# The loops of the attention stage and of the depthwise stage, written out on every engine

## The chip, the cores and the metric

The kernel runs on one core of a Trainium2 chip. The core has five engines that each run their own stream of instructions: TensorE (PE, matmuls), VectorE (DVE), ScalarE (ACT), GpSimd (POOL) and SyncE (SP, which issues most DMA transfers). They meet through semaphores. The metric is the device time of one execution in microseconds; the time before is the median of three runs.

## The reference

The input x is 4 images of 128 channels by 96 by 96 pixels, float32. Two layers are added to it, each after a group normalisation over 32 groups.

The first layer is an attention in windows with a local branch:

```python
local = bn2(conv1x1(x, w_local2)) + bn1(conv3x3(x, w_local1))
q, k, v = split(conv1x1(x, w_qkv))            # 16 heads of 8, windows of 8 x 8 pixels
attn = softmax(q @ k.T * dh ** -0.5 + bias)   # 64 x 64 for each window and head
out = attn @ v
out = avgpool(out, 8, 1) + avgpool(out, 1, 8) + local
out = conv1x1(bnp(depthwise_conv8x8(pad(out))), w_pw)
x = x + out
```

The second layer convolves half of the channels with kernels that depend on their means (depthwise, 3 x 3), the other half with a plain 3 x 3 convolution, and joins both by a 1 x 1 convolution.

## The kernel before, in words

The kernel has four stages, one after the other, with a barrier of all engines between them: preparation (weights, normalisation of x, stored as a high and a low float16 part), attention, depthwise, and finish (pointwise convolution and the whole second layer). Nearly all matmuls are done with operands split into a high and a low float16 part, three products for one.

**Attention stage.** The work is cut into 96 units; a unit is one half of a slab of 8 image rows, that is 6 windows of 64 pixels, with all heads. Four units make a turn (`STEP = 4`), and there are 24 turns (`TURNS = UNITS // STEP`). The units are software pipelined: in the step of unit u, TensorE projects keys, queries and values of unit u + 2 (`project`, and the 3 x 3 convolution `local`), computes the scores for the row maxima of unit u + 1 (`max_scores`), the scores of unit u (`scores`), the weighting of the values of units u and u - 1 (`weigh`) and the transposes of results (`turn_maxima`, line 736, once per unit, and `turn_values`). ScalarE takes projections out of PSUM and computes the exponentials, VectorE makes the low parts, the blocked queries and the row maxima, GpSimd the low part of the attention weights and the window order of the input, and SyncE copies keys and queries into blocked layouts, loads slabs and stores results.

The order of the work on each engine is written by hand: a function `unit(t, s)` on PE, ACT, POOL and DVE, and a function `turn(b, j, before)` on SP. Each engine's order is the same in every turn. Turn 0 is written out, since its first units lack what comes before them (`past(count)` is false for a count of zero or less). Turns 1 to 23 are a loop of the program: `pe.Fori(1, TURNS)` at line 835, `act.Fori` at 916, `pool.Fori` at 961, `dve.Fori` at 1061, and on SP two nested loops at lines 649, 651 and 653. In a loop the turn t is a register, so that the value of each wait (as `6 * u + w + 1`) and each address of a DMA that depends on t (`bass.ds`) is computed by register instructions on the engine itself, and the loop ends in a compare-and-branch.

**Depthwise stage.** Here the work is cut into 32 chunks of 4 channels for all images, 4 chunks to a turn (`DEEP = 4`), 8 turns. All five engines call one helper, `steps(engine, step)` at line 1130, which issues a lead-in, turn 0, a loop over turns 1 to 6 (`engine.Fori(1, TURNS - 1)` at line 1136) and the last turn.

**Finish stage.** It has loops as well, at lines 1503 and 1510 on PE and their like on the other engines; these are the same in both kernels.

Of the kernel before, what the change touches and what calls it, by code (L numbers as in the profile page):

```python
# [27 lines left out]
B, C, H, W = 4, 128, 96, 96  # L28
# [6 lines left out]
ROWS = H // WS  # L35
# [44 lines left out]
def build(nc, x, w_qkv, w_local1, bn1_s, bn1_b, w_local2, bn2_s, bn2_b, bands, bnp_s, bnp_b, w_pw,  # L80
          bias_t, bias_n, w_kernel, b_kernel, w_k, b_k, w_static, b_static, w_fuse, b_fuse,
          ident_d, eyes_d, mask_d, negmask_d, pick_d, grp_d, vpool_d, flip_d, out):
    with ExitStack() as top:
# [389 lines left out]
        with ExitStack() as ctx:  # L473
# [97 lines left out]
            def _(sp):  # L571
# [73 lines left out]
                sp.wait_ge(s_blank, 2 * BLANKS)  # L645
                block_keys(1, 1)
                copy_hi_queries(1, 1)
                turn(0, 0, None)
                with sp.Fori(1, ROWS // 2) as j:
                    turn(0, j, (0, j - 1))  # L650
                with sp.Fori(1, B) as b:
                    turn(b, 0, (b - 1, ROWS // 2 - 1))
                    with sp.Fori(1, ROWS // 2) as j:
                        turn(b, j, (b, j - 1))
                store_values(B - 1, ROWS // 2 - 1, 1, UNITS)
                for i in range(2):
                    sp.wait_ge(s_qblk2[i], 32 * (UNITS // 2 + 1 - i))
# [8 lines left out]
            def _(pe):  # L666
# [163 lines left out]
                    max_scores(0, 0, w)  # L830
                pe.wait_ge(s_max, UW)
                turn_maxima()
                for s in range(STEP):
                    unit(0, s)
                with pe.Fori(1, TURNS) as t:
                    for s in range(STEP):
                        unit(t, s)
                for w in range(UW - 2, UW):
# [5 lines left out]
            @block.scalar  # L844
            def _(act):
                def hi_parts(n, s, g):
                    act.wait_ge(s_proj, 7 * n + g + 1)
                    bank_, k = ps_p, s % 4
                    if g < GQ:
                        if past(n - 1):  # L850
                            act.wait_ge(s_p1, 6 * n - 6)
                            act.wait_ge(s_kz[s % 2], 64 * (n // 2))
                            act.wait_ge(s_kblk[s % 2], 16 * HALF * (n // 2))
                        act.activation(k_hi[s % 2][:, g - GK], bank_[:, 0:UN], ACT.Copy, scale=UNSCALE).then_inc(s_hi, 1)  # L854
                    elif g < GV:
                        hh = g - GQ
                        if past(6 * n - 6):
                            act.wait_ge(s_p1, 6 * n - 6)
                        if past(n - 1):
                            act.wait_ge(s_qblk, n - 1)  # L860
                            act.wait_ge(s_q1[s % 2], 16 * (n // 2))
                        act.activation(q_st[s % 2][:, hh], bank_[:, 0:UN], ACT.Copy, scale=QS).then_inc(s_hi, 1)
                    else:
                        if past(6 * n - 18):
                            act.wait_ge(s_av, 6 * n - 18)
                        for hh in range(2):
                            last = act.activation(value_slots(v_hi[k], hh, g), value_cols(bank_, hh), ACT.Copy)  # L867
                        last.then_inc(s_hi, 1)

                def weights(u, w):  # L870

                    act.wait_ge(s_p2, 6 * u + w + 1)
                    back = 6 * u + w + 1 - SLOTS
                    if past(back):
                        act.wait_ge(s_plo, back)
                        act.wait_ge(s_av, back)
                    act.activation(p32[w % SLOTS][:], ps_2[w % 2][:], ACT.Exp)  # L877
                    act.activation(p_hi[w % SLOTS][:], ps_2[w % 2][:], ACT.Exp).then_inc(s_exp, 1)  # L878

                def values_out(t, u, s, g):  # L880

                    i = s // 2 % 2
                    act.wait_ge(s_ot, 2 * u + g + 1)
                    if s % 2 == 0 and g == 0 and past(t):
                        act.wait_ge(s_ost[i], 16 * t)
                    src = ps_1[1][:, 0:3 * PIX].rearrange("p (w r c) -> p w r c", w=3, r=WS)
                    c0 = UC * (s % 2) + 3 * WS * g
                    act.activation(o_t[i][:, :, c0:c0 + 3 * WS].rearrange("p r (w c) -> p w r c", w=3), src,
                                   ACT.Copy).then_inc(s_ote, 1)

                def local_out(t, n, s):
                    act.wait_ge(s_proj, 7 * n + GL + 1)
                    i = (s // 2) % 2
                    if s % 2 == 0 and past(t + s // 4):
                        act.wait_ge(s_lst[i], 16 * (t + s // 4))
                    act.activation(loc[i][:, :, UC * (s % 2):UC * (s % 2) + UC],
                                   ps_l[:, 0:UN].rearrange("p (r c) -> p r c", r=WS), ACT.Identity,
                                   bias=vec(BLOC), scale=UNSCALE).then_inc(s_loc, 1)

                def unit(t, s):  # L900
                    u, n = STEP * t + s, STEP * t + s + 2
                    for w in range(UW):
                        hi_parts(n, s + 2, w)
                        weights(u, w)
                        if w == 3 and past(u):
                            values_out(t, u - 1, s - 1, 1)
                    local_out(t, n, s + 2)
                    values_out(t, u, s, 0)

                for n in range(2):  # L910
                    for g in range(GL):
                        hi_parts(n, n, g)
                    local_out(0, n, n)
                for s in range(STEP):
                    unit(0, s)
                with act.Fori(1, TURNS) as t:
                    for s in range(STEP):
                        unit(t, s)
                values_out(TURNS, UNITS - 1, STEP - 1, 1)

            @block.gpsimd
            def _(pool):
                def window_order(s, part):

                    i = (s // 2) % 2
                    src, dst = ((slab_hi, yw_hi), (slab_lo, yw_lo))[part]
                    pool.tensor_copy(dst[s % 2][:].rearrange("p w (r c) -> p w r c", r=WS), windows(src[i], s)).then_inc(s_yw, 1)

                def lo_weights(u, w):
                    pool.wait_ge(s_exp, 6 * u + w + 1)  # L930
                    if past(6 * u + w + 1 - SLOTS):
                        pool.wait_ge(s_av, 6 * u + w + 1 - SLOTS)
                    pool.tensor_tensor(p_lo[w % SLOTS][:], p32[w % SLOTS][:], p_hi[w % SLOTS][:],  # L933
                                       ALU.subtract).then_inc(s_plo, 1)

                def unit(t, s):
                    u, ahead = STEP * t + s, STEP * t + s + 3
                    if s % 2:
                        pool.wait_ge(s_slab[((s + 3) // 2) % 2], 32 * (t + 1 + (s + 3) // 4))
                    pool.wait_ge(s_proj, 7 * ahead - 8)  # L940
                    lo_weights(u, 0)
                    window_order(s + 3, 0)
                    lo_weights(u, 1)
                    window_order(s + 3, 1)
                    for w in range(2, UW):
                        lo_weights(u, w)

                for slot in range(2):
                    for g in range(2):
                        pool.memset(kz_hi[slot][g][:], 0.0).then_inc(s_blanked, 1)  # L950
                        pool.memset(kz_lo[slot][g][0:PIX], 0.0).then_inc(s_blanked, 1)
                for n in range(3):
                    if n != 1:
                        pool.wait_ge(s_slab[n // 2], 32)
                    if n == 2:
                        pool.wait_ge(s_proj, 7 * n - 8)
                    for part in range(2):
                        window_order(n, part)
                for s in range(STEP):
                    unit(0, s)  # L960
                with pool.Fori(1, TURNS) as t:
                    for s in range(STEP):
                        unit(t, s)

            @block.vector
            def _(dve):
# [89 lines left out]
                for w in range(UW):  # L1056
                    maxima(0, w)
                max_operand(0, 0)
                for s in range(STEP):
                    unit(0, s)  # L1060
                with dve.Fori(1, TURNS) as t:
                    for s in range(STEP):
                        unit(t, s)
                normalise(UNITS - 1, 1)
# [8 lines left out]
        with ExitStack() as ctx:  # L1073
# [56 lines left out]
            def steps(engine, step):  # L1130

                for j in range(1, DEEP):
                    step(-1, j)
                for j in range(DEEP):
                    step(0, j)
                with engine.Fori(1, TURNS - 1) as t:
                    for j in range(DEEP):
                        step(t, j)
                for j in range(DEEP):
                    step(TURNS - 1, j)  # L1140
# [654 lines left out]
```

## Time and profile before

| what | value |
|---|---|
| median of 3 runs | 3022.4 us (3020.78 to 3024.61) |
| profiled execution | 3023.59 us |
| its span, first to last instruction | 3021.8 us |
| mean granted clock of TensorE | 0.967 |
| PE busy | 2640.4 us (87% of the span) |
| DVE busy | 2031.7 us (67%) |
| ACT busy | 1582.7 us (52%) |
| POOL busy | 949.7 us (31%) |

Times are from one profiled execution. An engine's busy time is the union of its instructions; register, branch and semaphore instructions and the issuing of DMAs don't count as busy. In the trace these stand under the engine's sequencer (PEldq, DVEq, SPq and so on). PEld is the loading of weights into TensorE, which overlaps PE's matmuls. The granted clock is the share of its full speed (2.4 GHz) that TensorE was given. In square brackets behind an instruction stands the idle time of its engine just before it, and what ended it; "issue" means that no semaphore in the profile did.

### The profile page before, as it was taken

Reading aid. Unit: us, or ns where it says so; the run is one execution under the profiler, and the core shown is the slowest. Engines: PE = TensorE matmul, PEld = TensorE weight load, DVE = VectorE, ACT = ScalarE, POOL = GpSimd, SP = SyncE. Lnnn points to the kernel's source line nnn. Section 1 sums busy time; section 2 is a strip of 40 time slices with the busy share of each in tenths; the row PEclk is TensorE's granted clock in tenths of the full one; section 3 lists DMA queues with packets and bytes.
Section 4 is the critical chain, followed back from the end, with each engine's and each line's share of the span. In section 5 each row is a group of like instructions: output and inputs, shape, how many; then the busy total and the mean of one; then the engine's idle time right before and its main releaser. Section 6 shows DMA issues by size and latency. Waiting matters only on the chain. (4 is left out here: it accounts for less than half of the span.)

```text
span 3021.8 us, 95566 instructions
## 1 busy us (share of the span) xinstructions
PE 2640.4 (87%) x36631; PEld 1612.0 (53%) x36631; DVE 2031.7 (67%) x3330; ACT 1582.7 (52%) x2916; POOL 949.7 (31%) x890
## 2 busy tenths in 40 slices
PE   1039999999999999999999999986999984999999
PEld 1016666666666566666666666653444441555555
DVE  5747666666666666666666666658999967556451
ACT  4516555555555555556555555554555544334331
POOL 2014444444444444444444444432223213000000
PEclk9989999999999999999999999998999995999999
DMA  6834444444444444444444444448677645333411
GB/s 235 302 117 100 105 105 105 104 105 104 105 104 104 104 104 105 104 105 105 104 105 104 105 104 104 104 120 185 173 175 183 173 145 156 97 129 84 152 44 45
DMA packets 288437, 371.10 MB, mean 123 GB/s; under 512 B 177888, under 2 KB 254624, under 8 KB 287072
## 3 DMA queue, kind: packets, MB, share of 16 engines
q1 hardware_dynamic: 283152, 362.25, 45.6%
q8 instruction: 314, 5.14, 0.7%
q10 hardware_dynamic: 4560, 2.48, 0.4%
q0 software_dynamic: 384, 1.00, 0.1%
q14 instruction: 27, 0.22, 0.0%
HBM read 140.88 MB, written 100.59 MB: 80 GB/s over the span
## 5 line engine op out<-in xcount | busy, mean ns | idle before, releaser
L933 POOL TENSOR_TENSOR p_lo<-p,p_hi 128x512 f16<-128x512 f32 x576 | 670.3, 1164 | 1058.5 <-ACT p_hi L878 964.7
L877 ACT ACTIVATE p<-ps 128x512 f32<-128x512 f32 x576 | 344.1, 597 | 150.2 <-PE ps L761 124.8
L1002 DVE TENSOR_REDUCE mx<-ps 128x8 f32<-128x512 f32 x582 | 390.5, 684 | 24.6 <-PE ps L730 15.2
L878 ACT ACTIVATE p_hi<-ps 128x512 f16<-128x512 f32 x576 | 340.5, 591 | 0.0
L982 DVE TENSOR_TENSOR v_lo<-ps_p,v_hi 64x192 f16<-64x192 f32 x392 | 146.8, 375 | 260.1 <-ACT v_hi L867 256.3
L673 PE MATMUL ps_l<-slab_hi,wl_hi 128*128 128x384 f16 x882 | 302.3, 343 | 0.0
L674 PE MATMUL ps_l<-slab_lo,wl_hi 128*128 128x384 f16 x882 | 294.0, 333 | 0.0
L675 PE MATMUL ps_l<-slab_hi,wl_lo 128*128 128x384 f16 x882 | 293.7, 333 | 0.0
L1488 PE MATMUL ps_c<-z_hi,w_hi 128*128 128x384 f16 (+1 forms) x864 | 282.8, 327 | 11.6 <-DVE z_lo L1680 11.6
L971 DVE SCALAR_TENSOR_TENSOR k_lo<-ps_p,k_hi 64x384 f16<-64x384 f32 x196 | 107.3, 547 | 274.4 <-ACT k_hi L854 274.3
L993 DVE TENSOR_SCALAR qblk<-q_st,mask 128x768 f16<-128x768 f16 x388 | 288.3, 782 | 0.0
L1490 PE MATMUL ps_c<-z_hi,w_lo 128*128 128x384 f16 (+1 forms) x864 | 282.3, 327 | 0.0
L1489 PE MATMUL ps_c<-z_lo,w_hi 128*128 128x384 f16 (+1 forms) x864 | 282.2, 327 | 0.0
L779 PE MATMUL ps_o<-v_lo,p_hi 128*64 128x18 f16 x4608 | 271.1, 178 | 1.8 <-issue 1.8
L779 PE MATMUL ps_o<-v_hi,p_hi 128*64 128x18 f16 x4608 | 271.8, 178 | 0.0
L779 PE MATMUL ps_o<-v_hi,p_lo 128*64 128x18 f16 x4608 | 270.8, 178 | 0.0
L779 PEld LDWEIGHTS ps_o<-v_lo,p_hi 128*64 128x64 f16 x4608 | 232.9, 113 | 53.6 <-issue 6.4
L753 PE MATMUL ps<-shift,pick 128*64 128x512 f16 x1152 | 237.0, 408 | 25.5 <-DVE mx L1002 24.7
L779 PEld LDWEIGHTS ps_o<-v_hi,p_hi 128*64 128x64 f16 x4608 | 242.6, 113 | 21.9
L673 PE MATMUL ps_p<-yw_hi,wqk_hi 128*128 128x384 f16 x392 | 132.8, 339 | 119.4 <-issue 56.4
L779 PEld LDWEIGHTS ps_o<-v_hi,p_lo 128*64 128x64 f16 x4608 | 234.1, 114 | 0.0
L757 PE MATMUL ps<-qblk,kz_hi 128*64 128x256 f16 x2304 | 226.8, 278 | 0.0
(182 smaller groups left out, 5865.4 us busy)
## 6 DMA issues: line engine op xcount, KB each, us to landing
qblk<-qblk SPq DMA_DIRECT2D x194, 384.0 KB, 5.2
kz_hi<-k_hi SPq DMA_DIRECT2D x194, 96.0 KB, 2.0
xb<-in_x SPq DMA_DIRECT2D x4, 4608.0 KB, 15.0
local_d<-loc SPq DMA_DIRECT2D x48, 384.0 KB
attn_d<-o_t SPq DMA_DIRECT2D x48, 384.0 KB, 5.0
o_in<-attn_d SPq DMA_DIRECT2D x128, 144.0 KB, 3.7
l_in<-local_d SPq DMA_DIRECT2D x128, 144.0 KB, 3.8
taps<-in_bands SPq DMA_DIRECT2D x32, 576.0 KB, 5.0
```

The source lines that it names most:

```text
L673: pe.matmul(out, w_hi, m_hi, start=start, stop=False)
L674: pe.matmul(out, w_hi, m_lo, start=False, stop=False)
L675: return pe.matmul(out, w_lo, m_hi, start=False, stop=stop)
L779: mm = pe.matmul(ps_o[g][PIX * par:PIX * par + PIX, at:at + 2 * VC], stat[slot][:, h * PIX:(h + 1) * PIX], mov[k][:, w, h * 2 * VC:(h + 1) ...
L877: act.activation(p32[w % SLOTS][:], ps_2[w % 2][:], ACT.Exp)
L878: act.activation(p_hi[w % SLOTS][:], ps_2[w % 2][:], ACT.Exp).then_inc(s_exp, 1)
L933: pool.tensor_tensor(p_lo[w % SLOTS][:], p32[w % SLOTS][:], p_hi[w % SLOTS][:], ALU.subtract).then_inc(s_plo, 1)
L993: last = dve.tensor_scalar(qblk[s % 2][:, r].rearrange("p i n -> p (i n)"), q_st[s % 2][:].rearrange("p i n -> p (i n)"), mask[:, r:r + 1] ...
L1002: dve.tensor_reduce(mx[:, w * HALF:(w + 1) * HALF], ps_1[w % 2][:].rearrange("p (h j) -> p h j", h=HALF), AX.X, ALU.max).then_inc(s_max, 1)
L1488: pe.matmul(out_, w1_hi[b % 2][:, j, :], hi, start=(j == 0), stop=False)
L1489: pe.matmul(out_, w1_hi[b % 2][:, j, :], lo, start=False, stop=False)
L1490: mm = pe.matmul(out_, w1_lo[b % 2][:, j, :], hi, start=False, stop=(j == TAPS - 1))
```

## The change

Every loop named above is replaced by a loop of Python, which issues the instructions of each turn one after the other when the program is built. The turn is then a number, each wait has a constant value, each DMA a constant address, and there is no register code and no branch. What each engine does, in which order, on which tiles and behind which semaphores, is the same. On SP the two nested loops become one over the 24 turns, where `divmod` gives image and row pair of the turn and of the one before.

```diff
-                turn(0, 0, None)
-                with sp.Fori(1, ROWS // 2) as j:
-                    turn(0, j, (0, j - 1))
-                with sp.Fori(1, B) as b:
-                    turn(b, 0, (b - 1, ROWS // 2 - 1))
-                    with sp.Fori(1, ROWS // 2) as j:
-                        turn(b, j, (b, j - 1))
+                for t in range(TURNS):
+                    turn(*divmod(t, ROWS // 2), divmod(t - 1, ROWS // 2) if t else None)
...
-                for s in range(STEP):
-                    unit(0, s)
-                with pe.Fori(1, TURNS) as t:
+                for t in range(TURNS):
                     for s in range(STEP):
                         unit(t, s)
...
-                with engine.Fori(1, TURNS - 1) as t:
+                for t in range(1, TURNS - 1):
                     for j in range(DEEP):
                         step(t, j)
```

The edit at `pe.Fori` stands in the same form at `act.Fori`, `pool.Fori` and `dve.Fori`.

## Rows read from the trace of the kernel before

**Rows 1.** The page: busy tenths of PE and DVE in 40 slices.

```profile
PE   1039999999999999999999999986999984999999
DVE  5747666666666666666666666658999967556451
```

**Rows 2.** Windows: us, busy per engine (instructions), granted clock, DMA share, GB/s.

```profile
240.00:2025.00 1785.00, 1701.75 (x30019) 1092.77 (x30013) 1217.85 (x2280) 1052.63 (x2185) 768.43 (x760) 0.98 0.43 105
2058.00:2450.00 392.00, 354.73 (x2909) 184.96 (x2898) 368.44 (x356) 224.59 (x319) 113.97 (x30) 0.99 0.70 173
239.60:292.59 52.99, 52.66 (x951) 34.10 (x949) 36.91 (x73) 33.32 (x69) 24.32 (x25) 1.00 0.48 118
386.00:439.50 53.50, 52.75 (x950) 34.10 (x948) 37.63 (x73) 33.23 (x69) 24.32 (x24) 1.00 0.49 122
```

**Rows 3.** Time line of PE, transposes of the maxima: start us, us, instruction.

```profile
239.60 0.29 PE L736 MATMUL ps<-ident,mx 128*48 128x128 f32 x1
...
292.59 0.29 PE L736 MATMUL ps<-ident,mx 128*48 128x128 f32 x1
...
386.02 0.29 PE L736 MATMUL ps<-ident,mx 128*48 128x128 f32 x1
...
439.50 0.29 PE L736 MATMUL ps<-ident,mx 128*48 128x128 f32 x1
461.12 0.29 PE L736 MATMUL ps<-ident,mx 128*48 128x128 f32 x1
...
2025.01 0.29 PE L736 MATMUL ps<-ident,mx 128*48 128x128 f32 x1
```

**Rows 4.** Branches by line: count, duration ns min/median/max, first and last start us.

```profile
L835 PEldq COMPARE_BRANCH  x23: 79/3772/4072, 364.8 to 2025.8; - x23
...
L1061 DVEq COMPARE_BRANCH  x23: 50/56/67, 364.4 to 2025.4; - x23
...
L1136 PEldq COMPARE_BRANCH  x6: 76/210/239, 2169.3 to 2435.9; - x6
```

**Rows 5.** Time line of PE, its first matmul behind one edge.

```profile
444.10 0.50 PE L673 MATMUL ps_p<-yw_hi,wqk_hi 128*128 128x384 f16 x1 [2.20 <-issue]
```

**Rows 6.** Windows of 3.4 us behind two edges.

```profile
443.80:447.20 3.40, 3.10 (x27) 1.68 (x29) 0.63 (x2) 0.86 (x2) 0.00 (x0) 0.50 0.02 5
519.90:523.30 3.40, 3.06 (x47) 1.86 (x48) 1.57 (x4) 1.58 (x3) 0.21 (x1) 1.00 0.02 5
```

**Rows 7.** Time line of PEld in turn 0 and the loop; register code of line 743.

```profile
274.15 0.11 PEld L753 LDWEIGHTS ps<-shift,pick 128*64 128x64 f16 x2 [0.22 <-DVE mx L1002]
...
438.73 0.11 PEld L753 LDWEIGHTS ps<-shift,pick 128*64 128x64 f16 x2 [0.36 <-DVE mx L1002]
...
1856.86 0.11 PEld L779 LDWEIGHTS ps_o<-v_lo,p_hi 128*64 128x64 f16 x1 [0.99 <-issue]
...
L743 PEldq ALU_OP  x92: 32/32/36, 294.9 to 2009.2; - x92
```

**Rows 8.** Instruction queues: attention stage; turn 0 (two rows); the looped turn from 439.5.

```profile
q8 instruction: 284, 4.65, 1.1%
...
q8 instruction: 10, 0.16, 0.9%
q14 instruction: 4, 0.03, 0.1%
...
q8 instruction: 13, 0.21, 1.0%
```

**Rows 9.** Waits of SyncE from 240 to 293 us: total, times, longest.

```profile
SPq L590 <- ACT k_hi L854: 7.9, 3, 3.3
```

**Rows 10.** Time line of DVE, depthwise stage: one instruction per chunk.

```profile
2102.88 0.18 DVE L1315 COPY r_sum<-r_sum 96x16 f32<-96x16 f32 x1
2116.18 0.18 DVE L1315 COPY r_sum<-r_sum 96x16 f32<-96x16 f32 x1
2129.58 0.18 DVE L1315 COPY r_sum<-r_sum 96x16 f32<-96x16 f32 x1
```

More of the change, by code:

```diff
@@ L913, in _ @@
                     local_out(0, n, n)
-                for s in range(STEP):
-                    unit(0, s)
-                with act.Fori(1, TURNS) as t:
+                for t in range(TURNS):
                     for s in range(STEP):
@@ L958, in _ @@
                         window_order(n, part)
-                for s in range(STEP):
-                    unit(0, s)
-                with pool.Fori(1, TURNS) as t:
+                for t in range(TURNS):
                     for s in range(STEP):
@@ L1058, in _ @@
                 max_operand(0, 0)
-                for s in range(STEP):
-                    unit(0, s)
-                with dve.Fori(1, TURNS) as t:
+                for t in range(TURNS):
                     for s in range(STEP):
```

## The prediction

> **What bounds the kernel now.** I read the page first, then the windows of its stages, the time line of TensorE, the branches, and last the instruction queues and SyncE's waits. In the slices TensorE is full from the fourth slice to the twenty-seventh, VectorE full after that [rows 1]. The windows say the same: in the attention stage PE is busy 1701.75 of 1785.00 us, in the depthwise stage 354.73 of 392.00 us against VectorE's 368.44, which is 94% [rows 2]. So the attention stage goes at PE's pace and the depthwise stage at VectorE's. Both finish before the last stage starts, so time saved in either comes off the end.
>
> The attention stage has a marker: one transpose of the row maxima (L736) per unit, 97 in all, and its start is the unit's clock. Turn 0, which is written out already, shows 292.59 - 239.60 = 52.99 us for three units, 17.663 us each. Inside the first full turn of the loop the same three units take 439.50 - 386.02 = 53.48 us, 17.827 us each. The unit that follows, the first of the next turn, takes 461.12 - 439.50 = 21.62 us [rows 3]. So there are two losses: 3.8 us at that edge between two turns, and 0.16 us in each unit.
>
> The edge first. TensorE's branch at L835 lasts 3.8 us in the median (4.07 at most), the other engines' branch at the same edge 0.06 us (VectorE's row) [rows 4]. The branch of the depthwise loop lasts 0.21 us on PE, so length is no property of branches as such; it is this loop's. At the edge PE's next matmul starts at 444.10 us with 2.20 us of idle time before it that no semaphore ended [rows 5]. In the 3.4 us behind this edge PE ran at the lower of its two levels (granted clock 0.50, 1.2 GHz) after standing idle; behind the next edge it kept 1.00 [rows 6]. That is why one edge costs more than another. No other engine holds PE up there: it is PE's own instruction stream that is late.
>
> Then the 0.16 us per unit. The wait before the last score group of a unit, on VectorE's maxima, is 0.22 us in turn 0 and 0.36 us in the loop. That is 0.14 of the 0.16. In the loop each unit computes its wait values in registers: L743 alone is 92 ALU instructions of 32 ns on PE in 92 units, and it is none in turn 0 [rows 7].
>
> **The change, part by part.** TensorE's loop over turns 1 to 23: 22 taken branches go. All 92 units from 292.59 to 2025.01 us take 1732.42 us [rows 3]. Of that, 92 x 17.827 = 1640.1 us are clean units. The rest, 92.3 us, is 22 edges and two places where PE stopped for 0.99 us with nothing to wait for, in straight code (one at 1856.86 us, its like at 498.41) [rows 7]; so 90.3 us is edges, 4.1 us each, branch and slow clock together. With the loop written out there is no target to jump to, and I take edges at nothing. What hides the loading of instructions then is what hides it inside a turn: turn 0 took 10 pages of 16 KB while it ran at its best pace, and a looped turn takes 13, of which some are loaded again behind the jump [rows 8].
>
> The register code goes with the loop on all engines. Nearest row: turn 0 has the same instructions with constants, 17.663 us. 92 x (17.827 - 17.663) = 15.1 us. From both sides: 0, if turn 0 is short for another reason, and 92 x 0.164 = 15.1 us; I take the upper end, because the wait that shrinks in turn 0 is the one that VectorE's register code feeds.
>
> The two stops of 0.99 us look like pages that came late, and straight code keeps that risk. Bounds: none (0 us) to one per turn (24 us). I take two as now, 2.0 us.
>
> ScalarE's, GpSimd's, VectorE's and SyncE's loops over the units: their branches of about 0.06 us lie beside PE's work, worth nothing. What they get instead is code that has to be loaded: in turn 0 they and PE run new code, the other instruction queue brings 4 pages, and PE's units are the shortest of the run [rows 8, 3]. So I cost this at nothing; PE's work hides it. If that cover were gone, VectorE would be late first, since it feeds the wait of 0.22 us. It is busy 36.91 of 52.99 us in turn 0, ScalarE 33.32 and GpSimd 24.32, so each has 30% to spare, without the rest that an edge gives [rows 2]. SyncE issues the copies of keys and queries in the same order as before, none moved past another; it waits for ScalarE's key parts 7.9 us in those 53 us, so it also catches up within the units [rows 9].
>
> The loop over chunks of the depthwise stage, all engines: VectorE's period is 2116.18 - 2102.88 = 13.30 us inside a turn and 2129.58 - 2116.18 = 13.40 us over an edge [rows 10]. Six edges (one of them the loop's entry) at 0.10 are 0.6 us. Its written-out first turn has the same 13.30, so new code costs VectorE nothing there, and PE has slack.
>
> Sum: 1625.0 us for 92 units at 17.663, and 2.0 for late pages, against 1732.4: 105.4 us; with the depthwise stage 106.0 us. The profiled execution took 3023.6 us (1.8 over its span), which gives 2917.6; the median of the runs shown is 1.2 us below the profiled one, so by that it is 2916.4. I say 2917.
>
> A rule that speaks against this: the Trainium skill, "Advanced Engine Details and Errata", section Control Flow Timing, puts a compare-and-branch at about 108 ns. By it 22 edges would hold 2.4 us. The trace differs: 3.8 us at L835. The Trainium skill, "Runtime: NRT & Kernel Launch", section Instruction fetch mechanics, says that a taken branch to code outside the loaded window stalls until its page is fetched. By that rule the whole edge goes, and the long branch here beside the short one at L1136 agrees.
>
> **The rivals.**
> *The edge is not the branch's own.* If something else is late when a new turn begins (a slab, a store) and the branch only lies over it, then only a short branch goes. By L1136's row that is 22 x 0.21 = 4.6 us, and with 15.1 and 0.6 the time is 3003. For it: the profile names no releaser at 444.10 us. Against: VectorE passes the same edge in 0.06 us [rows 4], and a late engine or transfer would leave a semaphore as releaser.
>
> *The units stay at 17.83 us.* Turn 0 might be short because it comes first: its stores have no earlier stores to wait for. Then 15.1 us stay: 2933. Against it: the wait that differs is one on VectorE, none of a store.
>
> *A page comes late in every turn.* Straight code runs for 1.6 ms instead of 75 us at a time. With 24 stops of 1 us instead of two the time is 2940. For it: the two stops seen; against: 21 of the 23 looped turns have none.
>
> *Slower: PE starves on its own code.* The attention stage loads 284 pages now [rows 8]; at turn 0's 10 per turn the new code needs about 240. If pages come late as a rule, each costs the 0.99 us seen [rows 7]; from 106 late pages of 240 on the change loses, and at 140 it stands at 2918 + 138 = 3056. The jump gives the loader a fresh start of several pages, and that would be missing. Against it: units that lie up to 75 us behind a jump still go at 17.83 us [rows 3], and turn 0 has no jump ahead of it at all.
>
> **How the numbers follow.** Forecast (2910 to 2925) 0.85; units stay at 17.83 (2933) 0.07; a late page in every turn (2940) 0.03; the edge is not the branch's (3003) 0.03; starving (3056) 0.02. The likeliest is 2917. Upwards the range takes in the two cheap rivals, to 2940. Downwards no row offers more than two late pages fewer (2 us), and the kernel's own uncertainty of 0.2%, about 6 us, which is also what a measurement can tell from no change; that is 2910. Faster by over 0.2%: 0.85 + 0.07 + 0.03 + 0.03 = 0.98, of which I move 0.02 to no change for what the rows can't show. Slower 0.02.
>
> **What would show it.** Right: no branch on PE in the attention stage; the transposes 17.66 us apart throughout, the 97th at about 1918 us instead of 2025; granted clock 1.00 through the stage, where 0.98 stands now [rows 2]; about 10 pages of PE code per turn, and 4 per turn on the other instruction queue throughout instead of in turn 0 alone. Wrong: gaps of PE without a releaser at a regular distance (pages), the wait on VectorE's maxima at 0.36 us again (the unit's term), the depthwise period above 13.30, or a longer last stage, in which nothing is changed.

## The result, and the profile after

The changed kernel takes 2915.3 us (median of 4 runs, 2913.7 to 2915.9) against 3021.6 us (the three runs of the table above and one more): a ratio of 0.9649, with a 95% interval from 0.9632 to 0.9666. The profiled execution took 2915.34 us, its span is 2913.5 us. Predicted were 2917, with 2910 to 2940 as the range.

The page of the changed kernel, slices and instruction queues:

```profile
PE   1039999999999999999999999959999966999999
DVE  5746766677667666676676667769999947556441
...
q8 instruction: 286, 4.69, 0.7%
...
q14 instruction: 100, 0.82, 0.1%
```

TensorE is as full as before, in shorter slices (2913.5 / 40 = 72.8 us for 75.5): the dip between the attention and the depthwise stage is the 27th slice here, and the 27th and 28th in [rows 1]. Windows of the changed kernel, the same columns as [rows 2]:

```profile
240.00:1917.00 1677.00, 1666.53 (x30018) 1079.06 (x30014) 1166.64 (x2279) 1053.75 (x2185) 768.36 (x761) 1.00 0.46 112
1950.00:2343.00 393.00, 356.74 (x2917) 185.62 (x2910) 369.69 (x356) 223.54 (x319) 114.86 (x30) 0.99 0.71 173
311.00:364.00 53.00, 52.67 (x949) 34.09 (x948) 36.93 (x73) 33.32 (x70) 24.19 (x24) 1.00 0.50 124
1800.00:1853.00 53.00, 52.67 (x954) 34.11 (x950) 36.91 (x72) 33.32 (x70) 24.42 (x25) 1.00 0.42 100
```

The first row holds the attention stage: the same 30,018 matmuls, in 108 us less, with a granted clock of 1.00 where it was 0.98. The last two rows are three units near the beginning and three near the end. They agree with each other and with turn 0 of before to 0.03 us of busy time, but for GpSimd (24.19 to 24.42 us) and the transfers. The transposes of the changed kernel, the time line of PE:

```profile
293.20 0.29 PE L731 MATMUL ps<-ident,mx 128*48 128x128 f32 x1
310.86 0.29 PE L731 MATMUL ps<-ident,mx 128*48 128x128 f32 x1
...
363.83 0.29 PE L731 MATMUL ps<-ident,mx 128*48 128x128 f32 x1
381.49 0.29 PE L731 MATMUL ps<-ident,mx 128*48 128x128 f32 x1
...
1917.76 0.29 PE L731 MATMUL ps<-ident,mx 128*48 128x128 f32 x1
```

The 92 units from 293.20 us on take 1917.76 - 293.20 = 1624.56 us, 17.658 us each, against 1732.42 us [rows 3]. The first of a turn (363.83 to 381.49) takes 17.66 us like the others. The ledger by the two spans is then: the 92 units -107.9 us, all that is ahead of them +0.6, the way from the last transpose to the depthwise stage -0.3, the depthwise stage -0.3, the rest -0.4; together -108.2 us of span.

The wait on the maxima, the time line of PEld, and one period of the depthwise stage, the time line of DVE:

```profile
433.69 0.11 PEld L748 LDWEIGHTS ps<-shift,pick 128*64 128x64 f16 x2 [0.22 <-DVE mx L991]
...
2141.71 0.18 DVE L1302 COPY r_sum<-r_sum 96x16 f32<-96x16 f32 x1
2153.58 1.75 DVE L1299 SCALAR_TENSOR_TENSOR r_sum<-sum,l_in 96x1536 f32<-96x1536 f32 x1 [0.77 <-POOL sum L1180]
2155.37 0.18 DVE L1302 COPY r_sum<-r_sum 96x16 f32<-96x16 f32 x1
```

The wait is 0.22 us, as in turn 0 of before [rows 7]. The period of the depthwise stage is 13.30 us everywhere but here, where it is 2155.37 - 2141.71 = 13.66.

### The profile page after: what moved, and what is told of

Same layout as the page of the kernel before. It is cut to its first block and busy times, and to the rows that moved or that the text cites. A ratio compares the mean times of both kernels' runs of the same rounds, so it can differ in the third digit from the quotient of the medians.

```text
span 2913.5 us, 88767 instructions
## 1 busy us (share of the span) xinstructions
PE 2606.8 (89%) x36631; PEld 1598.8 (55%) x36631; DVE 1980.6 (68%) x3330; ACT 1582.1 (54%) x2916; POOL 950.5 (33%) x890
## 5 line engine op out<-in xcount | busy, mean ns | idle before, releaser
L924 POOL TENSOR_TENSOR p_lo<-p,p_hi 128x512 f16<-128x512 f32 x576 | 679.3, 1179 | 950.6 <-ACT p_hi L871 710.1
L982 DVE TENSOR_SCALAR qblk<-q_st,mask 128x768 f16<-128x768 f16 x388 | 233.5, 643 | 0.0
L756 PE MATMUL ps<-qblk,kz_lo 128*64 128x256 f16 x2304 | 222.3, 273 | 0.0
## 6 DMA issues: line engine op xcount, KB each, us to landing
xb<-in_x SPq DMA_DIRECT2D x4, 4608.0 KB, 15.1
```

The source lines that it names most:

```text
L982: last = dve.tensor_scalar(qblk[s % 2][:, r].rearrange("p i n -> p (i n)"), q_st[s % 2][:].rearrange("p i n -> p (i n)"), mask[:, r:r + 1] ...
```

## The experiments

Each is an edit of the kernel before or of the changed one. The theory to be tested is that the edge between turns is TensorE's own jump to code that it doesn't hold; the rival is that something else is late when a turn begins.

**One engine or the others.** First only TensorE's loop was written out, then only those of the other four engines.

```diff
# pe_only, in the attention stage
-                for s in range(STEP):
-                    unit(0, s)
-                with pe.Fori(1, TURNS) as t:
+                for t in range(TURNS):
                     for s in range(STEP):
                         unit(t, s)
# others_only: the same at act.Fori, pool.Fori, dve.Fori, and SP's loop as in the change; pe.Fori stays
# the loop of the depthwise stage stays in both
```

> Only TensorE's loop over the turns of the attention stage is written out; all other loops stay, that of the depthwise stage too. My theory, that the edge is TensorE's own jump to code that is not loaded, and that 0.14 of the 0.16 us per unit come from VectorE's register code: the 22 edges go (90 us), the units stay close to 17.8 us, so about 2931 us; if TensorE's own register code makes the 0.16 us, 2917. The rival, that something on another engine is late when a turn begins: the gap at the edge stays nearly whole and the time is about 3000 or more.

> The complement: the attention loops of SyncE, ScalarE, GpSimd and VectorE are written out, TensorE's stays. My theory: TensorE's branch still lasts about 3.8 us and the edges still cost 4.1 us each; the units fall to about 17.68 us, so about 3008 us. The rival: the edges shrink to a short branch, and the time is below 2940 us.

Measured: 2930.0 us (ratio 0.9711, 0.9691 to 0.9730) and 3001.9 us (0.9949, 0.9929 to 0.9969), where the kernel before stood at 3016.6 on that chip. The transposes of pe_only, first and last of the 92 units, and the wait on the maxima, time lines of PE and PEld:

```profile
287.94 0.29 PE L736 MATMUL ps<-ident,mx 128*48 128x128 f32 x1
...
1927.84 0.29 PE L736 MATMUL ps<-ident,mx 128*48 128x128 f32 x1
...
429.76 0.11 PEld L753 LDWEIGHTS ps<-shift,pick 128*64 128x64 f16 x2 [0.36 <-DVE mx L1000]
```

1639.90 us for 92 units is 17.825 us each: all 22 edges are gone, the unit is the looped one of before. In others_only the branch and the transposes across an edge and inside a turn read:

```profile
L830 PEldq COMPARE_BRANCH  x23: 79/3532/3987, 363.0 to 2002.2; - x23
...
362.18 0.29 PE L731 MATMUL ps<-ident,mx 128*48 128x128 f32 x1
384.23 0.29 PE L731 MATMUL ps<-ident,mx 128*48 128x128 f32 x1
419.55 0.29 PE L731 MATMUL ps<-ident,mx 128*48 128x128 f32 x1
437.21 0.29 PE L731 MATMUL ps<-ident,mx 128*48 128x128 f32 x1
```

The branch is long still (3.5 us median), the first unit of this turn takes 22.05 us (20.0 to 22.1 over the 22 edges, 3.7 us above the other units in the mean), and the units inside a turn 17.66 us. So the edge belongs to TensorE's loop alone, and the 0.16 us per unit to the others' loops alone; TensorE's own register code costs nothing that shows. With these loops go their register code and one branch of about 0.06 us per turn; the gain comes in every unit, so it is not the branch. The two halves of the change add up: 3016.6 less 86.6 and 14.7 us is 2915.3 us, the changed kernel's time. (The 106 us of the result were counted from 3021.6 us.)

The two runs also tell the instruction queues apart. In the attention stage q8 brings 240 packets in pe_only and 284 in others_only, as in the kernel before; q14 brings 10 and 78. So q8 carries TensorE's code, and q14 that of the others.

**Half as many edges.** TensorE's loop has two turns in its body.

```diff
-                for s in range(STEP):
-                    unit(0, s)
-                with pe.Fori(1, TURNS) as t:
-                    for s in range(STEP):
-                        unit(t, s)
+                for t in range(2):
+                    for s in range(STEP):
+                        unit(t, s)
+                with pe.Fori(1, TURNS // 2) as h:
+                    for s in range(STEP):
+                        unit(2 * h, s)
+                    for s in range(STEP):
+                        unit(2 * h + 1, s)
```

> TensorE's attention loop has two turns in its body, turns 0 and 1 ahead of it: 10 taken branches in place of 22, all else as before. If each edge has a fixed price for the jump, 12 x 4.1 = 49 us go: about 2972 us. If the branch gets dearer with the length of the body, less goes; if the cost belongs to each turn and not to the jump, about 3020 us, no change.

Measured: 2973.4 us (ratio 0.9856, 0.9831 to 0.9881). Transposes and branch:

```profile
290.66 0.29 PE L736 MATMUL ps<-ident,mx 128*48 128x128 f32 x1
...
1977.08 0.29 PE L736 MATMUL ps<-ident,mx 128*48 128x128 f32 x1
...
L836 PEldq COMPARE_BRANCH  x11: 79/3997/5012, 505.6 to 1977.9; - x11
```

The 92 units take 1686.42 us, 46.0 us less than before where 49 were expected. Ten edges are left, and the ten units over them take 45.2 us more than ten of 17.827 us, 4.5 each. So the cost goes with the jumps and not with the turns; one jump is a little dearer than in the short body. The trace shows where: the ten branches last 4.15 us in the mean, three of them 4.9 to 5.0, where the 22 of before last 3.75, while the time at the lower clock is nearly the same, 3.4 us per edge for 3.3. Why three branches are longer is not shown.

**How long a body may be.** If an engine holds a part of its code, a short body has no edge. The first kernel has a shorter body in the attention stage: it leaves out two of the three products of `weigh`.

```diff
# one_product_loop, in weigh
-                        terms = ((p_hi, v_hi), (p_hi, v_lo), (p_lo, v_hi))
+                        terms = ((p_hi, v_hi),)
...
-                                               mov[k][:, w, h * 2 * VC:(h + 1) * 2 * VC], start=(i == 0), stop=(i == 2))
+                                               mov[k][:, w, h * 2 * VC:(h + 1) * 2 * VC], start=(i == 0), stop=(i == 0))
```

> The kernel before with two of the three products of the weighting of the values left out (the low part of the values and the low part of the weights), so that a turn has about 30% fewer instructions on TensorE; the loops stay. If the edge comes from a body that is longer than what the engine holds of its code, a body short enough has a branch of about 0.2 us, as in the depthwise loop, and no gap behind it. If it comes from this stage, with its transfers and its order, the branch stays near 3.8 us.

Counted between two branches in the traces, a turn has 1868 instructions on TensorE here, 2636 before, and the depthwise body 832. The branch:

```profile
L835 PEldq COMPARE_BRANCH  x23: 79/3592/4147, 355.9 to 1929.3; - x23
```

It stayed long (the run took 2926.6 us, with less work than the others). That alone spoke for the rival, that the stage makes the branch long. So the length was changed in the depthwise stage instead, where the branch is short, and on TensorE alone:

```diff
# dw_body8 (dw_body6: 6 for 8 and range(0, 4))
-                steps(pe, step)
+                mix(0, 0, 0)
+                for n in range(4):
+                    mix(0, n + 1, n + 1)
+                    depthwise(0, n, n)
+                with pe.Fori(0, 3) as h:
+                    for c in range(8):
+                        mix(h, c + 1, 8 * h + 5 + c)
+                        depthwise(h, c, 8 * h + 4 + c)
+                for n in range(28, 32):
...
```

> The kernel before, with TensorE's loop of the depthwise stage over 8 chunks in its body instead of 4 (3 passes, 2 taken branches); nothing else is changed. The first look at a shorter body in the attention stage (1868 instructions on TensorE) left the branch at 3.4 to 4.1 us, the depthwise body of 832 has 0.21. If length alone decides, 1664 instructions get a branch of 2 us or more here too, under the same transfers that let 832 pass. If the attention stage itself makes the branch long, it stays at 0.2 us here. The time stays within 2 us of before, since VectorE bounds this stage.

> The same with 6 chunks in the body, about 1250 instructions on TensorE (4 passes, 3 taken branches). By the theory that length decides, this brackets the length: long (2 us or more) or short (0.2 us). By the other theory it is short. I expect long: behind a jump the attention stage loads four pages of 16 KB in a quick row, and 1250 instructions are nearly five.

The branch of the depthwise loop in dw_body8, then one period of VectorE over its edge; behind them the branch in dw_body6:

```profile
L1247 PEldq COMPARE_BRANCH  x3: 79/3545/3649, 2215.7 to 2431.1; - x3
...
2215.86 0.18 DVE L1326 COPY r_sum<-r_sum 96x16 f32<-96x16 f32 x1
...
2230.31 0.18 DVE L1326 COPY r_sum<-r_sum 96x16 f32<-96x16 f32 x1
```

```profile
L1247 PEldq COMPARE_BRANCH  x4: 83/222/244, 2182.1 to 2421.9; - x4
```

With 8 chunks (1664 instructions by the count of 4) the branch goes from 0.21 to 3.5 us, in the same stage and under the same transfers; with 6 chunks (1248) it stays at 0.22. (Counted between branches, the two traces have 1660 and 1246.) So the length of the body decides, between 1248 and 1664 instructions. My guess that 1250 are too many was wrong.

The instruction queue shows why. Here is the queue of TensorE's code in dw_body8 over the two passes behind a taken branch, 2215.7 to 2431.1 us:

```profile
q8 instruction: 18, 0.29, 0.6%
```

In dw_body6 five pages come on q8 in the first pass (2101.9 to 2182.1 us) and none in the three that follow (2182.1 to 2421.9 us); in the kernel before none comes from the first branch of this loop to its last. So the body that is too long has its code loaded again, 18 pages in two passes, and the short one is held.

In dw_body8 the period over the edge is 14.45 us instead of 13.40: the jump costs 1.05 us even where VectorE is the bound and TensorE has room. The totals, 3018.2 and 3009.2 us in one run each beside 3016.3 of the kernel before, are too uncertain to tell these few us.

**Whose register code.** With TensorE's loop VectorE's was written out, then ScalarE's as well, the same edit at `dve.Fori` and `act.Fori`.

> TensorE's and VectorE's attention loops are written out, those of ScalarE, GpSimd and SyncE stay. With TensorE's alone the units stayed at 17.82 us. If VectorE's register code makes the 0.16 us, as I said, they are 17.66 us here and the time is about 15 us below that run; if it is ScalarE's or another's, they stay at 17.8.

> TensorE's, VectorE's and ScalarE's attention loops are written out, GpSimd's and SyncE's stay. With TensorE and VectorE the units were 17.74 us, half way. If ScalarE's register code is the other half, as it stands ahead of each part that VectorE takes, units are 17.66 us and the time is 7 us below that run; if it is GpSimd's or SyncE's, they stay at 17.74.

Measured: 2920.5 and 2912.1 us, one run each. The transposes and the wait in pe_and_dve, then the wait in pe_dve_act:

```profile
290.38 0.29 PE L736 MATMUL ps<-ident,mx 128*48 128x128 f32 x1
...
1922.10 0.29 PE L736 MATMUL ps<-ident,mx 128*48 128x128 f32 x1
...
431.49 0.11 PEld L753 LDWEIGHTS ps<-shift,pick 128*64 128x64 f16 x2 [0.29 <-DVE mx L1000]
```

```profile
429.40 0.11 PEld L753 LDWEIGHTS ps<-shift,pick 128*64 128x64 f16 x2 [0.23 <-DVE mx L998]
```

The unit is 1631.72 / 92 = 17.736 us with VectorE's code gone. In pe_dve_act it is 17.660 us, the changed kernel's. The wait goes 0.36, 0.29, 0.23. So VectorE's loop makes half of the 0.16 us and ScalarE's the other half. That fits the order of the work, since ScalarE takes each projection out first and VectorE only then; the order itself was not varied. GpSimd's and SyncE's loops could have stayed at no cost that shows.

**The loops that are left.** The finish stage was written out too, beside the changed kernel on the same chip.

```diff
-                with pe.Fori(1, TQ) as q:
+                for q in range(1, TQ):
...
-                    with pe.Fori(1, TQ - 1) as t:
+                    for t in range(1, TQ - 1):
# and the same at the loops of act, dve and pool in that stage
```

> The changed kernel itself, on the same chip as the next kernel, as its measure: about 2915 us.

> The changed kernel with the loops of the finish stage written out as well, on all engines. Their bodies are short (529 instructions on TensorE, branch 0.22 us), and TensorE's groups of 27 matmuls go at 4.42 us in the written-out and in the looped turns alike. By the theory that only a body too long for what the engine holds pays for its jump, this gives less than 1.5 us against the changed kernel; if every loop costs, 8 edges would give 4 us or more.

Measured: 2912.9 us (2912.8 to 2913.4) against 2914.4 (2911.5 to 2915.6) for the changed kernel. The medians differ by 1.5 us, inside the spread of the latter. By the traces, from the first pointwise matmul to the end it is 2911.02 - 2396.47 = 514.55 us against 2912.01 - 2397.44 = 514.57 us. Short loops cost nothing here, and no version beats the changed kernel by an amount that these runs can tell.

## Why the prediction was right, and where a step was off

- *The edge is TensorE's jump, 90.3 us.* Right. pe_only shows it by itself, others_only shows that nothing else does it, and dw_body8 makes such an edge where there was none. By the rule of the Trainium skill, "Runtime: NRT & Kernel Launch", section Instruction fetch mechanics, a taken branch whose target is outside the current window of two pages stalls until the target's page is fetched. The stall is there in dw_body8 (branch 3.5 us, pages loaded again); the size of the window differs, since dw_body6 jumps back at 0.22 us, and loads nothing, over a body for which five pages came. The runs put the limit for TensorE here between 1248 and 1664 instructions.
- *The register code, 15.1 us.* Right in size: 17.658 us per unit, 92 x 0.169 = 15.5 us. The reason was half right. I laid the wait to VectorE's register code alone; ScalarE's loop makes the other half (17.736 us per unit with VectorE's gone, 17.660 with both).
- *Two late pages, 2.0 us.* Off: none came. In the changed kernel no gap of PE between the first and the last of the 92 units is over 0.5 us. The stops appeared only in kernels where TensorE still jumps (two of them in the kernel before). That these stops are late pages was not shown, nor why they go with the jumps. The 2.0 us are most of what lies between the sum from the profiled execution, 2917.6 us, and the 2915.3 us of the profiled execution after.
- *New code costs the other engines nothing.* Right in the attention stage, where 78 pages come on their queue, 3 per turn where I said 4, and TensorE's take 240, 10 per turn as said. In the depthwise stage the step failed by a third of a us, and showed a sign of being wrong that the prediction names: the six edges gave their 0.6 us, but one period is 13.66 us. The stage gained 0.27 us instead of 0.6. In that period both semaphores that VectorE waits for have come by 2153.13 us, and it starts 0.45 us later, at 2153.58, where it starts 0.09 us later in the chunks beside it. So VectorE itself is late. The delay stands at the same chunk in all three profiles of a written-out depthwise loop, and a page on the other queue starts at 2154.8 us, 1.2 us behind the delayed start; that VectorE's code was late is argued from that, not shown.
- *The clock.* Right: 1.00 through the stage. The slow stretches behind the edges were part of the 4.1 us and went with them.

The rivals: "the edge is not the branch's own" fell with pe_only and others_only; "units stay at 17.83" is what pe_only shows and the full change does not; "a late page in every turn" and "PE starves on its own code" fell with the units of 17.66 us at both ends of the stage.

## What to carry to other kernels

Look for the branch of a loop in the trace, and compare its duration between loops. On TensorE 0.2 us went with a body that is held, 3.3 us and more with one that is loaded again at each pass (VectorE's branches took 0.05 to 0.07 us throughout). Where TensorE bounds a stage, a body of its loop should either be short (1248 instructions were, weight loads counted) or not be a loop at all; code written out streamed without a stop at 10 pages per 71 us. Here only the loops of the two engines that feed TensorE's wait, ScalarE and VectorE, held register code worth taking out.

## What the runs showed of the hardware

- TensorE passes over a back edge in 0.2 us with a body of 1248 instructions and in 3.5 us with one of 1664, in the same stage. Behind the first no page of code is loaded, behind the second nine per pass.
- The edge costs a little more than its branch says: 4.1 us in the mean, for branches of 3.75 us. Less of the branch shows, since matmuls already issued run on under it (at [rows 5] 2.20 us of idle time are left, 2.6 us in the mean); but the lower clock behind it is added. The 92 units of the kernel before have 71.7 us at a granted clock of 0.50, 3.3 us per edge. At half the clock that costs 1.6 us, by an estimate.
- The kernel with the edges scatters more: 3009.3 to 3020.4 us in 7 runs on the last chip, against 2911.5 to 2915.6 us in 4 runs without them. The clock goes with it: the attention stage is the same code before, in dw_body8 and in dw_body6, and its 92 units take 1732.4, 1730.0 and 1721.7 us, with 71.7, 71.7 and 51.2 us of them at the lower clock. That this holds for all the runs is likely from these three profiles, and not shown.
